# A gated recurrent-attention layer on 8 cores: the combine with the residual done by halves, each half stored on its own, and the weight loads waited for in other groups

## The chip, the cores and the metric

The kernel runs on all 8 cores of one Trainium2 chip. Each core computes one of the 8 sequences of the batch, with all the weights to itself; the cores don't talk to one another. The metric is the time on the device in microseconds (us) of the slowest core, as a median over runs.

## The reference, cut to what matters

```python
xn = _layernorm(x, axis=-1)                        # x: 8 x 4096 x 1024
q = phi(xn @ W_Q.T); k = phi(xn @ W_K.T); v = xn @ W_V.T     # 8 heads of 64, phi = elu + 1
# scan over time: S = g*S + k v^T ; z = g*z + k ; num = S^T q ; den = z.q + EPS
gate = sigmoid(xn @ W_g_w.T + W_g_b)
s = ((num / den) * gate) @ W_O.T
h = square(relu(xn @ W_fc.T)); y = h @ W_proj.T    # 1024 -> 4096 -> 1024
# five steps: mem = 0.9*mem + y - reset ; spk = (mem > 1)
g = silu(mean of the five spikes)
out = x + s * g
```

## The kernel before

A core takes its 4096 tokens in 32 chunks of 128 tokens, two chunks to a supertile, so there are 16 supertiles. The program is unrolled and has no loop on the chip. Weights are loaded once, from float32 in memory to bfloat16 in SBUF, by GpSimd's DMA queue (lines 182 to 189): wq in four pieces, then wk, wv, wg, wo, then the two large ones, fc and pj, of 8 MB each, and behind them the tokens of the first two chunks. TensorE waits for the four pieces of wq before its first transposes, for fc before the first feed-forward matmul (line 707), and for pj before the first projection matmul (line 711).

One supertile goes like this. For each of its two chunks (`cc` 0 and 1): the q, k, gate and v projections, the in-chunk attention and the update of the recurrent state SSB. Then come 32 steps of fc and pj matmuls for both chunks together (`emit_fc`, `emit_pj`), the output projection with wo, and the spike count with its SiLU (`spike_group`), which leaves the factor g in the tile G. In between, the tokens of the next supertile are normalised and transposed into XR.

`emit_combine` ends a chunk: VectorE multiplies the two halves of s (512 columns each, in PSUM) by G into OUTB (the same memory as the tile MEM; line 833), GpSimd adds the tokens from XF (line 842), and SyncE stores the 128x1024 result (line 849). The combine of chunk 0 stands at the end of its supertile. That of chunk 1 is put off (`pending_c1`): it stands in the next supertile, on VectorE between the copies of k into ZP (lines 480, 482) and the copy of v out of PSUM (line 520). The tile VAUG (v times a decay factor; line 525) and the masked attention AT (lines 544, 547) come right behind it, and TensorE's transposes of k (line 564) wait for AT.

Each engine runs its own list in program order. The helper `Eng.op` puts a drain ahead of an instruction where it touches a tile that an earlier one of the same engine wrote; `Eng.wait` puts a wait on another engine's counter or on a DMA's. TensorE starts the first q projection of a supertile once chunk 0's two multiplications are done (line 429, `combine_mul`), because they read its PSUM banks.

Of the kernel before, what the change touches and what calls it, by code (L numbers as in the profile page):

```python
# [13 lines left out]
D = 1024  # L14
FH = 512
# [74 lines left out]
def build_program(T):  # L90
    nch = T // CH
# [49 lines left out]
    OUTB = MEM  # L141
# [39 lines left out]

    for i4 in range(4):
        E_gp.dma(wq[:, i4 * 2 * FH:(i4 + 1) * 2 * FH],
                 wq_d[:, i4 * 2 * FH:(i4 + 1) * 2 * FH], f"lq{i4}")
    for w_sb, w_dr, wkey in [(wk, wk_d, "lk"), (wv, wv_d, "lv"),
                             (wg, wg_d, "lg"), (wo, wo_d, "lo")]:
        E_gp.dma(w_sb[:], w_dr, wkey)
    E_gp.dma(fc[:], fc_d, "wt2")
    E_gp.dma(pj[:], pj_d, "wt3")

# [87 lines left out]

    for i4 in range(4):
        E_pe.wait(E_gp, (f"lq{i4}", 1), dma=True)  # L280
    E_pe.wait(E_v, c_ssb0)
# [122 lines left out]
    combine_mul = {-1: 0, -2: 0}  # L404
    store_cnt = {-1: ("st", 0)}
    c_vtab = E_v.count
# [13 lines left out]
    for sti in range(nst):  # L420
        c0 = sti * ST
        chunks = [c0, c0 + 1]
        for cc, ch in enumerate(chunks):
            qbank, kbank = pb[2], pb[3]
            if sti == 0 and cc == 0:
                for i4 in range(4):
                    E_pe.wait(E_gp, (f"lq{i4}", 1), dma=True)
            if cc == 0:
# [277 lines left out]
        if sti == 0:  # L706
            E_pe.wait(E_gp, ("wt2", 1), dma=True)
        emit_fc(0)
        emit_fc(1)
        if sti == 0:  # L710
            E_pe.wait(E_gp, ("wt3", 1), dma=True)
        for ft in range(1, 32):
# [22 lines left out]
        E_v.wait(E_pe, c_yready)  # L735
        E_v.wait(E_sy, store_cnt.get(c0 - 1, ("st", 0)), dma=True)
        E_v.wait(E_gp, combine_done.get(c0 - 1, 0))
# [82 lines left out]
        def emit_combine(cc, ch, xguard, s_tail, g_tail):  # L820
            if xguard:
                E_gp.wait(E_pe, xguard)
            E_gp.wait(E_gp, combine_done.get(ch - 1, 0))
            xc = E_gp.dma(XF[:], x_tok_d[ch], "xc")
            E_v.wait(E_pe, wo_done[ch])
            E_v.wait(E_sy, store_cnt.get(ch - 1, ("st", 0)), dma=True)
            E_v.wait(E_s, s_tail)
            E_v.wait(E_gp, g_tail)
            sbanks = ((pb[2], "pb2"), (pb[3], "pb3")) if cc == 0 else \
                     ((pb[5], "pb5"), (pb[0], "pb0"))  # L830
            for doh in range(2):
                sb_, sbk = sbanks[doh]
                c_mul = E_v.op(lambda e, doh=doh, cc=cc, sb_=sb_: e.tensor_tensor(  # L833
                    out=OUTB[:, doh * FH:(doh + 1) * FH], in0=sb_[:, 0:FH],
                    in1=G[:, cc * D + doh * FH:cc * D + (doh + 1) * FH],
                    op=ALU.mult),
                    reads=(sbk, "G"), writes=("MEM",), inc=(doh == 1))
            combine_mul[ch] = c_mul
            E_gp.wait(E_gp, xc, dma=True)
            E_gp.wait(E_v, c_mul)  # L840
            for doh in range(2):
                c_comb = E_gp.op(lambda e, doh=doh: e.tensor_tensor(  # L842
                    out=OUTB[:, doh * FH:(doh + 1) * FH],
                    in0=OUTB[:, doh * FH:(doh + 1) * FH],
                    in1=XF[:, doh * FH:(doh + 1) * FH], op=ALU.add),
                    reads=("MEM", "XF"), writes=("MEM",), inc=(doh == 1))
            combine_done[ch] = c_comb
            E_sy.wait(E_gp, c_comb)
            store_cnt[ch] = E_sy.dma(out_d[ch], OUTB[:, 0:D], "st")

# [38 lines left out]
    if pending_c1 is not None:  # L889
        pending_c1()  # L890
        pending_c1 = None
    E_sy.wait(E_sy, store_cnt[nch - 1], dma=True)

# [90 lines left out]
```

How the kernel before makes its waits and increments, by code:

```python
            def run(e, fn=fn):  # L52
                fn(e).then_inc(me.sem, 1)
# [17 lines left out]
        def run(e, d=dst_ap, s=src_ap, key=key):  # L71
            e.dma_start(out=d, in_=s).then_inc(me.dsem[key], 16)
# [3 lines left out]
    def wait(self, other, value, dma=False):  # L76
        if dma:
            key, n = value
            if n <= 0:
                return
            o = other
            self.prog.append(lambda e: e.wait_ge(o.dsem[key], n * 16))
        else:
            if value <= 0:
                return
            o = other
            self.prog.append(lambda e: e.wait_ge(o.sem, value))
```

## Time and profile before

| what | us |
|---|---|
| two timed runs | 2233.82 and 2242.16 |
| their median | 2237.99 |
| the profiled execution | 2056.12 |
| its span, on the slowest core | 2054.6 |
| spans of the 8 cores in it | 2049.5 to 2054.6 |
| mean granted TensorE clock of the cores in it | 0.893 to 0.897 |

The profiled execution is 8% shorter than the timed runs. Times below are microseconds from the start of its span on the slowest core, core 7. DVE is VectorE, ACT ScalarE, POOL GpSimd, PE TensorE, SPq the queue of SyncE. In a row of the timeline the first number is the start, the second the time to the end of the group, and the bracket at the end says how long the engine had been idle before it and what released it.

### The profile page before, as it was taken

The numbers are of one execution on the slowest core, as the hardware profiler recorded it, in microseconds if no ns is written. First come the engines' busy times: TensorE is split into PE (matmuls) and PEld (weight loads), VectorE is DVE, ScalarE is ACT, GpSimd is POOL, SyncE is SP. The second block draws the span as 40 slices with busy tenths as digits, with TensorE's granted clock in tenths as the row PEclk, the third lists the DMA queues.
The fourth block names the chain that finished last, engine by engine and source line by source line (L and its number), as shares of the span: only waits on it lengthen the run. The fifth ranks groups of instructions, "written<-read, shape, count | busy, mean of one in ns | idle before, by whom it ended". The sixth has DMA issues, their size and how long they took to land.

```text
span 2054.6 us, 35605 instructions; the slowest of 8 cores (2049.5 to 2054.6 us)
## 1 busy us (share of the span) xinstructions
PE 1546.3 (75%) x12130; PEld 1032.1 (50%) x12130; DVE 771.6 (38%) x1608; ACT 601.7 (29%) x1241; POOL 255.2 (12%) x846
## 2 busy tenths in 40 slices
PE   0005979878796968879696978879696987879695
PEld 0004646455564646455564645456464645556462
DVE  1003253443425253443525343442525344352533
ACT  1003232323324233333324232322323333332322
POOL 1002011020302011020201102020201102020101
PEclk9998989889898988989798998989798888979898
DMA  9970010110201010010201011020101001020100
GB/s 154 164 124 11 1 37 6 22 22 1 42 1 38 5 37 7 6 37 1 42 1 37 7 21 22 1 42 1 42 1 37 6 6 37 1 42 1 37 1 26
DMA packets 16722, 57.99 MB, mean 28 GB/s; under 512 B 2715, under 2 KB 2724, under 8 KB 15524
## 3 DMA queue, kind: packets, MB, share of 16 engines
q0 software_dynamic: 10912, 38.80, 12.1%
q1 hardware_dynamic: 5636, 16.92, 2.6%
q8 instruction: 103, 1.69, 0.3%
q14 instruction: 71, 0.58, 0.1%
HBM read 77.74 MB, written 16.78 MB: 46 GB/s over the span
## 4 chain that ended last, share of the span: by engine, by line
PE 63%; DVE 12%; issue 6%; ACT 6%; DVEq 5%; another core or an unknown queue 5%; DMA 1%; POOLq 1%; ACTq 0%; SPq 0%; POOL 0%
PE pb L178 63%; DVEq L38 5%; DVE MEM L810 2%; DVE MEM L833 2%; ACT SGN L805 1%; DVE KF L476 1%; DVE AT L547 1%; DVE VT L520 1%; ACT SCRB L472 1%; DMA dls<-dl 1%; ACT KF L470 1%; DVE SGN L776 1%; ACT SGN L771 1%; POOLq L38 1%
## 5 line engine op out<-in xcount | busy, mean ns | idle before, releaser
L178 PE MATMUL pb<-XR,fc_sb 128*128 128x256 bf16 x4096 | 554.3, 281 | 0.0
L178 PE MATMUL pb<-pj_sb,H 128*128 128x512 bf16 x2048 | 532.2, 383 | 6.2 <-DVE H L684 6.1
L178 PEld LDWEIGHTS pb<-XR,fc_sb 128*128 128x128 bf16 x4096 | 412.0, 101 | 162.6 <-issue 3.0
L684 DVE TENSOR_TENSOR H<-H,pb 128x256 bf16<-128x256 bf16 x512 | 215.8, 422 | 660.5 <-ACT H L679 659.6
L679 ACT ACTIVATE H<-pb 128x256 bf16<-128x256 f32 x512 | 197.2, 385 | 738.8 <-PE pb L178 738.8
L178 PEld LDWEIGHTS pb<-pj_sb,H 128*128 128x128 bf16 x2048 | 199.8, 99 | 152.9 <-issue 22.1
L72 POOL DMA_DIRECT2D XF<-x_tok x32 | 18.8, 587 | 1077.3 <-PE pbT L381 1068.2
L381 PE MATMUL pbT<-identb_sb,XF 128*128 128x128 bf16 x256 | 20.2, 224 | 175.0 <-ACT XF L372 173.4
L178 PE MATMUL pb<-XR,wq_sb 128*128 128x128 bf16 x1024 | 112.9, 309 | 45.0 <-DVE MEM L833 45.0
L178 PEld LDWEIGHTS pb<-XR,wq_sb 128*128 128x128 bf16 x1024 | 105.7, 146 | 48.3 <-issue 47.2
L178 PE MATMUL pb<-SGN,identb_sb 128*128 128x512 bf16 x192 | 82.3, 456 | 60.6 <-DVE SGN L776 26.3
L303 ACT ACTIVATE XF<-XT 128x1024 bf16<-128x1024 bf16 x32 | 33.8, 1057 | 290.8 <-DMA XT<-x_tok 281.7
L381 PEld LDWEIGHTS pbT<-identb_sb,XF 128*128 128x128 bf16 x256 | 15.4, 99 | 191.2 <-issue 191.2
L842 POOL TENSOR_TENSOR MEM<-MEM,XF 128x512 f32<-128x512 f32 x64 | 73.5, 1149 | 249.8 <-DVE MEM L833 187.7
L776 DVE TENSOR_SCALAR SGN<-pb 128x512 bf16<-128x512 f32 x96 | 66.2, 690 | 44.9 <-PE pb L178 42.0
L178 PEld LDWEIGHTS pb<-SGN,identb_sb 128*128 128x128 bf16 x192 | 19.4, 101 | 123.3 <-issue 122.9
L178 PE MATMUL pb<-XR,wk_sb 128*128 128x128 bf16 x1024 | 77.8, 246 | 0.0
L178 PEld LDWEIGHTS pb<-XR,wk_sb 128*128 128x128 bf16 x1024 | 75.2, 114 | 0.0
L564 PE MATMUL pbT<-identb_sb,KF 128*128 128x128 bf16 x128 | 13.2, 230 | 79.5 <-DVE AT L547 79.5
L454 DVE SCALAR_TENSOR_TENSOR QF<-pb,SCRB 128x512 bf16<-128x512 f32 x32 | 22.1, 692 | 127.4 <-ACT SCRB L450 127.4
L178 PE MATMUL pb<-wv_sb,XR 128*128 128x512 bf16 x256 | 60.4, 378 | 12.7 <-DVE KF L476 12.7
L178 PE MATMUL pb<-XR,wg_sb 128*128 128x128 bf16 x1024 | 62.3, 219 | 9.8 <-DVE QF L454 9.8
(127 smaller groups left out, 1560.0 us busy)
## 6 DMA issues: line engine op xcount, KB each, us to landing
out<-MEM SPq DMA_DIRECT2D x32, 512.0 KB, 2.9
fc_sb<-fc POOLq DMA_DIRECT2D x1, 8192.0 KB, 84.8
pj_sb<-pj POOLq DMA_DIRECT2D x1, 8192.0 KB, 134.4
XT<-x_tok POOLq DMA_DIRECT2D x32, 256.0 KB, 4.3
XF<-x_tok POOLq DMA_DIRECT2D x32, 256.0 KB, 4.7
wq_sb<-wq POOLq DMA_DIRECT2D x4, 256.0 KB, 9.3
wk_sb<-wk POOLq DMA_DIRECT2D x1, 1024.0 KB, 18.5
wv_sb<-wv POOLq DMA_DIRECT2D x1, 1024.0 KB, 23.7
```

Source lines behind the costliest of these rows:

```text
L38: self.prog.append(lambda e: e.drain())
L178: return e.matmul(out_ap, lhsT_ap, rhs_ap, start=start, stop=stop, tile_position=tp)
L303: E_s.op(lambda e, b=buf: e.activation(XF[:], b[:], AF.Identity, accum_out=st_[:, 0:1]), reads=(key,), writes=("XF",))
L381: c_T = E_pe.op(lambda e, dk=dk: e.transpose(pbT[:, dk * P:(dk + 1) * P], XF[:, dk * P:(dk + 1) * P], identb[:]), reads=("XF", "identb"), ...
L454: c_qf = E_v.op(lambda e: e.scalar_tensor_tensor(out=QF[:], in0=qbank[:, 0:FH], scalar=0.0, in1=SCRB[:], op0=ALU.max, op1=ALU.add), reads= ...
L470: E_s.op(lambda e: e.activation(KF[:], kbank[:, 0:FH], AF.Relu, scale=-1.0), reads=("pb3",), writes=("KF",))
L679: lambda e, b=bank, ft=ft: e.activation(H2[ft % 2][:], b[:, 0:ST * CH], AF.Relu),
L684: lambda e, b=bank, ft=ft: e.tensor_tensor(out=H2[ft % 2][:], in0=H2[ft % 2][:], in1=b[:, 0:ST * CH], op=ALU.mult),
L776: vc = E_v.op(lambda e, bufO=bufO, j=j, c=cO: e.tensor_scalar(out=bufO[:, 0:FH], in0=pb[c["bk"]][:, 0:FH], scalar1=THS[j], scalar2=2.0, op ...
L810: E_v.op(lambda e, c=c, zoff=zoff: e.tensor_scalar(out=c["MB"], in0=c["accb"][:, 0:FH], scalar1=0.05, scalar2=zoff, op0=ALU.mult, op1=ALU. ...
L833: c_mul = E_v.op(lambda e, doh=doh, cc=cc, sb_=sb_: e.tensor_tensor(out=OUTB[:, doh * FH:(doh + 1) * FH], in0=sb_[:, 0:FH], in1=G[:, cc * ...
L842: c_comb = E_gp.op(lambda e, doh=doh: e.tensor_tensor(out=OUTB[:, doh * FH:(doh + 1) * FH], in0=OUTB[:, doh * FH:(doh + 1) * FH], in1=XF[: ...
```

## The change

Four edits. (1) wq is loaded by one DMA and not four, and TensorE waits for that one. (2) pj and fc count on the same semaphore, and TensorE waits for both before its first fc matmul; the later wait for pj is gone. (3) In the combine, each half is multiplied, added and stored before the next half is taken up in the program: GpSimd's first addition waits only for VectorE's first multiplication, and the output goes out in two DMAs of 128x512. (4) Each half's multiplication waits only for the store of the same half of the chunk before; the first instruction behind the feed-forward stage (line 755) waits for both halves' stores.

```diff
-    for i4 in range(4):
-        E_gp.dma(wq[:, i4 * 2 * FH:(i4 + 1) * 2 * FH],
-                 wq_d[:, i4 * 2 * FH:(i4 + 1) * 2 * FH], f"lq{i4}")
-    for w_sb, w_dr, wkey in [(wk, wk_d, "lk"), (wv, wv_d, "lv"),
-                             (wg, wg_d, "lg"), (wo, wo_d, "lo")]:
+    for w_sb, w_dr, wkey in [(wq, wq_d, "lq"), (wk, wk_d, "lk"),
+                             (wv, wv_d, "lv"), (wg, wg_d, "lg"),
+                             (wo, wo_d, "lo")]:
         E_gp.dma(w_sb[:], w_dr, wkey)
     E_gp.dma(fc[:], fc_d, "wt2")
-    E_gp.dma(pj[:], pj_d, "wt3")
+    E_gp.dma(pj[:], pj_d, "wt2")
...
         if sti == 0:
-            E_pe.wait(E_gp, ("wt2", 1), dma=True)
+            E_pe.wait(E_gp, ("wt2", 2), dma=True)
         emit_fc(0)
         emit_fc(1)
-        if sti == 0:
-            E_pe.wait(E_gp, ("wt3", 1), dma=True)
...
-        E_v.wait(E_sy, store_cnt.get(c0 - 1, ("st", 0)), dma=True)
+        for doh_ in range(2):
+            E_v.wait(E_sy, store_half.get((c0 - 1, doh_), (f"st{doh_}", 0)),
+                     dma=True)
...
             E_v.wait(E_pe, wo_done[ch])
-            E_v.wait(E_sy, store_cnt.get(ch - 1, ("st", 0)), dma=True)
             E_v.wait(E_s, s_tail)
             E_v.wait(E_gp, g_tail)
...
+            E_gp.wait(E_gp, xc, dma=True)
             for doh in range(2):
                 sb_, sbk = sbanks[doh]
+                E_v.wait(E_sy, store_half.get((ch - 1, doh), (f"st{doh}", 0)),
+                         dma=True)
                 c_mul = E_v.op(lambda e, doh=doh, cc=cc, sb_=sb_: e.tensor_tensor(
                     out=OUTB[:, doh * FH:(doh + 1) * FH], in0=sb_[:, 0:FH],
                     in1=G[:, cc * D + doh * FH:cc * D + (doh + 1) * FH],
                     op=ALU.mult),
-                    reads=(sbk, "G"), writes=("MEM",), inc=(doh == 1))
-            combine_mul[ch] = c_mul
-            E_gp.wait(E_gp, xc, dma=True)
-            E_gp.wait(E_v, c_mul)
-            for doh in range(2):
+                    reads=(sbk, "G"), writes=("MEM",), inc=True)
+                E_gp.wait(E_v, c_mul)
                 c_comb = E_gp.op(lambda e, doh=doh: e.tensor_tensor(
                     out=OUTB[:, doh * FH:(doh + 1) * FH],
                     in0=OUTB[:, doh * FH:(doh + 1) * FH],
                     in1=XF[:, doh * FH:(doh + 1) * FH], op=ALU.add),
-                    reads=("MEM", "XF"), writes=("MEM",), inc=(doh == 1))
+                    reads=("MEM", "XF"), writes=("MEM",), inc=True)
+                E_sy.wait(E_gp, c_comb)
+                store_half[(ch, doh)] = E_sy.dma(
+                    out_d[ch][:, doh * FH:(doh + 1) * FH],
+                    OUTB[:, doh * FH:(doh + 1) * FH], f"st{doh}")
+            combine_mul[ch] = c_mul
             combine_done[ch] = c_comb
-            E_sy.wait(E_gp, c_comb)
-            store_cnt[ch] = E_sy.dma(out_d[ch], OUTB[:, 0:D], "st")
```

On VectorE, in the second supertile, where the put-off combine of chunk 1 stands between the copies of k and the copy of v, the kernel before has these rows (q_sy_st is the counter of the output's stores, sem_gp, sem_pe and sem_s those of GpSimd, TensorE and ScalarE):

```order
L476 SCALAR_TENSOR_TENSOR KF<-pb,SCRB 128x512 [waits sem_pe,sem_s]
L480 COPY ZP<-KF 64x512
L482 COPY ZP<-KF 64x512
L833 TENSOR_TENSOR MEM<-pb,G 128x512 [waits sem_pe,q_sy_st,sem_s,sem_gp]
L833 TENSOR_TENSOR MEM<-pb,G 128x512
L520 CAST VT<-pb 128x512 [waits sem_pe]
L525 TENSOR_TENSOR VAUG<-VT,KGM 128x8x64
```

and the changed kernel has these:

```order
L472 SCALAR_TENSOR_TENSOR KF<-pb,SCRB 128x512 [waits sem_pe,sem_s]
L476 COPY ZP<-KF 64x512
L478 COPY ZP<-KF 64x512
L831 TENSOR_TENSOR MEM<-pb,G 128x512 [waits sem_pe,sem_s,sem_gp,q_sy_st0]
L831 TENSOR_TENSOR MEM<-pb,G 128x512 [waits q_sy_st1]
L516 CAST VT<-pb 128x512 [waits sem_pe]
L521 TENSOR_TENSOR VAUG<-VT,KGM 128x8x64
```

No instruction of VectorE has moved; the second multiplication has a wait of its own, on the store of the second half. On GpSimd, at the end of the first supertile and the start of the second (both combines), the kernel before has

```order
L72 DMA XF<-x_tok 128x1024 [waits sem_pe]
L842 TENSOR_TENSOR MEM<-MEM,XF 128x512 [waits q_gp_xc,sem_v]
L842 TENSOR_TENSOR MEM<-MEM,XF 128x512
L72 DMA XF<-x_tok 128x1024 [waits sem_pe,sem_gp]
L842 TENSOR_TENSOR MEM<-MEM,XF 128x512 [waits q_gp_xc,sem_v]
L842 TENSOR_TENSOR MEM<-MEM,XF 128x512
L72 DMA XT<-x_tok 128x1024 [waits sem_s]
```

and the changed kernel

```order
L72 DMA XF<-x_tok 128x1024 [waits sem_pe]
L837 TENSOR_TENSOR MEM<-MEM,XF 128x512 [waits q_gp_xc,sem_v]
L837 TENSOR_TENSOR MEM<-MEM,XF 128x512 [waits sem_v]
L72 DMA XF<-x_tok 128x1024 [waits sem_pe,sem_gp]
L837 TENSOR_TENSOR MEM<-MEM,XF 128x512 [waits q_gp_xc,sem_v]
L837 TENSOR_TENSOR MEM<-MEM,XF 128x512 [waits sem_v]
L72 DMA XT<-x_tok 128x1024 [waits sem_s]
```

Here too the order stands; the wait on VectorE (sem_v), which covered both multiplications ahead of the first addition, is split, and each addition waits for its own half.

## Rows read from the trace of the kernel before

**Rows 1.** The page: its span, and the engines' shares of the chain that ended last.

```profile
span 2054.6 us, 35605 instructions; the slowest of 8 cores (2049.5 to 2054.6 us)
...
PE 63%; DVE 12%; issue 6%; ACT 6%; DVEq 5%; another core or an unknown queue 5%; DMA 1%; POOLq 1%; ACTq 0%; SPq 0%; POOL 0%
```

**Rows 2.** Timeline of the start: wq's four issues and the first tokens' arrival.

```profile
1.54 2.29 POOL L72 DMA_DIRECT2D wq_sb<-wq  x4 [0.86 <-POOLq L94]
...
142.40 1.06 ACT L303 ACTIVATE XF<-XT 128x1024 bf16<-128x1024 bf16 x1 [102.68 <-DMA XT<-x_tok]
```

**Rows 3.** Waits: waiter <- what was waited for: us in total, times, longest.

```profile
PE pbT L564 <- DVE AT L547: 79.5, 32, 2.7
...
DVE MEM L833 <- DMA out<-MEM: 5.9, 1, 5.9
```

**Rows 4.** Timeline of the second supertile, around the combine of chunk 1.

```profile
293.50 1.46 DVE L833 TENSOR_TENSOR MEM<-pb,G 128x512 f32<-128x512 f32 x2
294.87 0.69 DVE L520 CAST VT<-pb 128x512 bf16<-128x512 f32 x1
...
295.27 1.14 POOL L842 TENSOR_TENSOR MEM<-MEM,XF 128x512 f32<-128x512 f32 x1 [6.50 <-DVE MEM L833]
295.63 1.07 DVE L525 TENSOR_TENSOR VAUG<-VT,KGM 128x512 bf16<-128x512 bf16 x1
296.56 1.15 POOL L842 TENSOR_TENSOR MEM<-MEM,XF 128x512 f32<-128x512 f32 x1 [0.15 <-issue]
296.62 0.68 DVE L544 TENSOR_TENSOR AT<-pb,DMASK 128x512 bf16<-128x512 f32 x1
...
297.98 0.42 DVE L552 TENSOR_TENSOR QF<-QF,GQF 128x512 bf16<-128x512 bf16 x1
...
298.32 0.38 PE L564 MATMUL pbT<-identb_sb,KF 128*128 128x128 bf16 x4 [2.61 <-DVE AT L547]
```

**Rows 5.** Timeline of the end of the first supertile, around the combine of chunk 0.

```profile
281.42 0.68 DVE L390 COPY XR<-pbT 128x1024 bf16<-128x1024 bf16 x1
282.20 1.46 DVE L833 TENSOR_TENSOR MEM<-pb,G 128x512 f32<-128x512 f32 x2
...
283.91 3.57 PE L178 MATMUL pb<-XR,wq_sb 128*128 128x128 bf16 x32 [3.30 <-DVE MEM L833]
285.13 1.15 POOL L842 TENSOR_TENSOR MEM<-MEM,XF 128x512 f32<-128x512 f32 x1 [3.37 <-DMA XF<-x_tok]
...
288.20 0.57 POOL L72 DMA_DIRECT2D XF<-x_tok  x1 [0.54 <-POOL MEM L842]
```

**Rows 6.** The tile VAUG: durations in ns of its instructions, shortest/median/longest.

```profile
L525 DVE TENSOR_TENSOR VAUG<-VT,KGM x32: 429/430/1076, 178.0 to 1955.0; 128x512 bf16<-128x512 bf16 x32
```

**Rows 7.** VectorE's timeline in the third supertile, the combine of chunk 1.

```profile
409.97 0.69 DVE L833 TENSOR_TENSOR MEM<-pb,G 128x512 f32<-128x512 f32 x1
411.11 0.69 DVE L833 TENSOR_TENSOR MEM<-pb,G 128x512 f32<-128x512 f32 x1 [0.44 <-issue]
...
412.47 1.08 DVE L525 TENSOR_TENSOR VAUG<-VT,KGM 128x512 bf16<-128x512 bf16 x1
```

**Rows 8.** Timeline of the end of the program, from the combine of chunk 30.

```profile
2040.95 1.14 POOL L842 TENSOR_TENSOR MEM<-MEM,XF 128x512 f32<-128x512 f32 x1 [101.93 <-DVE MEM L833]
...
2043.93 0.57 POOL L72 DMA_DIRECT2D XF<-x_tok  x1 [0.54 <-POOL MEM L842]
...
2049.15 1.14 POOL L842 TENSOR_TENSOR MEM<-MEM,XF 128x512 f32<-128x512 f32 x1 [4.65 <-DMA XF<-x_tok]
```

**Rows 9.** DMA issues: KB each, median us from issue to landing.

```profile
out<-MEM SPq DMA_DIRECT2D x32, 512.0 KB, 2.9
```

**Rows 10.** Line 755: durations in ns, first and last start.

```profile
L755 DVE TENSOR_SCALAR MEM<-pb x16: 692/692/693, 262.1 to 2020.2; 128x512 f32<-128x512 f32 x16
```

**Rows 11.** Two supertiles, L755 to L755: length, busy (x) PE PEld DVE ACT POOL, PEclk.

```profile
614.29:730.70 116.41, 96.51 (x758) 64.47 (x756) 47.73 (x97) 36.94 (x76) 15.54 (x52) 0.88 0.10 19
...
1433.18:1551.95 118.77, 98.31 (x759) 64.92 (x758) 47.70 (x97) 36.98 (x76) 15.69 (x52) 0.87 0.09 19
```

More of the change, by code:

```diff
@@ L277, in build_program @@
                 reads=("SCRB", "G128B"), writes=("GDEC",), inc=(p_ == 3 and r_ == 1))
-    for i4 in range(4):
-        E_pe.wait(E_gp, (f"lq{i4}", 1), dma=True)
+    E_pe.wait(E_gp, ("lq", 1), dma=True)
     E_pe.wait(E_v, c_ssb0)
@@ L404, in build_program @@
     combine_mul = {-1: 0, -2: 0}
-    store_cnt = {-1: ("st", 0)}
+    store_half = {}
     c_vtab = E_v.count
@@ L425, in build_program @@
             if sti == 0 and cc == 0:
-                for i4 in range(4):
-                    E_pe.wait(E_gp, (f"lq{i4}", 1), dma=True)
+                E_pe.wait(E_gp, ("lq", 1), dma=True)
             if cc == 0:
@@ L891, in build_program @@
         pending_c1 = None
-    E_sy.wait(E_sy, store_cnt[nch - 1], dma=True)
+    E_sy.wait(E_sy, store_half[(nch - 1, 0)], dma=True)
+    E_sy.wait(E_sy, store_half[(nch - 1, 1)], dma=True)
     for E in (E_pe, E_v, E_s, E_sy, E_gp):
```

## The prediction

> **What bounds the kernel now.** I read the page first, then the chain that ended last. TensorE holds 63% of that chain and VectorE 12% [rows 1], so an edit on VectorE or GpSimd matters only where TensorE waits for it. I then read the start, the waits, and the two stretches of a supertile in which a combine stands. Over the 15 stretches from one supertile's line 755 to the next, a supertile takes 117.2 us ((2020.2 - 262.1) / 15, from the first and last start of that line) [rows 10]; two of them show how far they differ [rows 11].
>
> At the start the engines wait for the load queue: ScalarE's first statistics begin at 142.40, after 102.68 us of idleness, when the first tokens land [rows 2]. These are queued behind pj, so pj has landed by then. At the combine of chunk 0 TensorE has been idle 3.30 us and starts right behind the second multiplication, 283.91 against 282.20 + 1.46 = 283.66 [rows 5]. At the combine of chunk 1 VectorE works without a pause and TensorE stands for 2.61 us until AT is there [rows 4]; over all chunks this wait is 79.5 us [rows 3]. So what shortens VectorE's list between the multiplications and AT shortens the supertile.
>
> **The loads (edits 1 and 2).** The wait for pj ahead of the first fc matmul costs 0: the matmul lies behind the first tokens, and these behind pj. The queue issues wq in 2.29 us [rows 2] and would need about a quarter of that for one DMA; the issues behind it come 1.7 us earlier. But all issues are done within the first 10 us, and the same bytes then keep the queue busy until the tokens land. I take 0. Bounds: -1.7 us if all of the earlier issue were to show at 142.40, +1.7 us if one large piece were to start that much later than four small ones.
>
> **The combine of chunk 0.** The two multiplications run as before. The additions there start at 285.13, released by XF's landing and not by VectorE [rows 5], so splitting VectorE's wait moves neither. Only the first half's store starts earlier, by one addition. SyncE issues twice as many stores, with nothing else in its queue. XF for chunk 1 is issued behind the second addition, 288.20, as before.
>
> **The combine of chunk 1.** Here GpSimd had waited 6.50 us for VectorE, so XF had landed and VectorE's signal decides [rows 4]. Count from the first multiplication, t = 0 at 293.50. Before: the second multiplication ends at 1.46, the first addition starts 0.31 later, at 1.77, and ends at 2.91; VAUG starts at 2.13 and lasts 1.07, to 3.20; the second addition starts at 3.06; AT starts at 3.12. VAUG takes 430 ns in most of its 32 instances and 1.07 us where an addition lies across it [rows 4, 6]; that is the case in all 15 combines of chunk 1. It was held up 0.64 us, and ended 0.29 after the addition.
>
> After: the first multiplication ends at 0.69, so the first addition starts at 0.69 + 0.31 = 1.00 and ends at 2.14. The second can follow 1.29 behind the first (296.56 - 295.27), at 2.29. VAUG wants to start at 2.13, with at most a hundredth of the first addition left and the second not begun. So it runs in 0.43, to 2.56. AT starts at 2.48, and TensorE's transposes as much earlier: a gain of 0.64 us. QF (line 552), also a multiplication of two SBUF tiles, starts 1.36 behind AT, at 3.84; the second addition, even if VAUG holds it until 2.56, is over at 3.71. Nothing new collides.
>
> In the third supertile the second multiplication comes 0.45 us late [rows 7]. There the second addition can start at 2.29 as well, but VAUG wants to start at 2.50 and would wait for 3.44; with the same 0.29 it ends at 3.73, where it ended at 3.58. That is +0.15 us, once. Sum over the 15: 14 x -0.64 + 0.15 = -8.8 us.
>
> The Trainium skill (SBUF — State Buffer, "SBUF: two separate sides") says that VectorE and GpSimd share a pair of ports under an exclusive lock, held for the whole instruction by whichever starts first, and that on VectorE's side operations with two SBUF inputs or in a 2-port mode need it. The rows agree for VAUG, which has two SBUF inputs, 1.07 against 0.43 us, and for AT, which reads PSUM and stays at 0.68 beside an addition. The rule also speaks against this change: it moves an addition next to work that it hadn't touched. By it nothing is lost on the second multiplication, which reads PSUM.
>
> **Added waits.** A wait stands between the two multiplications (31 times with something to wait for) and one more ahead of line 755 (15 times). The stores that they name have landed long before, 2.9 us after issue [rows 9]; only at the end of the program had a multiplication waited for a store, once, 5.9 us [rows 3]. For the instruction alone: the multiplications behind four waits start 0.10 us after XR's copy ends (282.20 against 282.10), where the drained pair of v's copy and VAUG leaves 0.07 (295.63 against 294.87 + 0.69) without a wait [rows 4, 5]. So a wait costs about a hundredth. I take 0.02 x 46 = +0.9 us; bounds 0 and 0.06 x 46 = 2.8.
>
> **The end.** From 2040.95 on the chain is additions, XF's DMA, additions, store [rows 8]. The first addition starts 0.77 earlier, at 2040.18 (the second multiplication's own 0.69 and the step to it), the second ends as much earlier, and with it XF's issue at 2043.93 and the additions at 2049.15. That is -0.77. The last store is half as large and starts after its own addition: up to another 0.5 less. I take -1.0; bounds -0.5 and -1.5. In a sentence of its own: the Trainium skill (DMA: Bandwidth & Descriptors, from its fit of about 2.0 us plus bytes over 436 GB/s) would make a 512 KB store 3.2 us where the row has 2.9, and an estimate of 2.6 for half of it, so that halving a store saves little and the fixed part is paid twice; here both are hidden but for the last.
>
> **Sum.** 0 - 8.8 + 0.9 - 1.0 = -8.9 us against the profiled execution: 2056.1 becomes 2047.2, 0.4% less. The runs shown have a median of 2237.99, 181.9 us above that execution, and no row tells where those lie. The held-up VAUG is not TensorE work, so I carry the sum over in microseconds and not in per cent: 2238.0 - 8.9 = 2229.1. About 2% is what a measurement of this kernel can tell from no change; the forecast is inside it.
>
> **The rivals.**
>
> *The gain is given back by the clock.* The mean granted clock of a supertile is 0.87 to 0.90, TensorE changes between its two levels several times in each, and supertiles with the same work take 116.41 or 118.77 us [rows 11]. Shortening a wait shifts where the changes fall. If TensorE then stood at 1.2 GHz a little longer, 0.6 us a supertile would be gone: 2238. For it speaks a spread four times the gain; against it that the 15 supertiles of the trace already see the changes fall at many places, and only 2 of them take over 118 us, so that a mean should move little. It can also go the other way, as far as -1 us more a supertile, 2229 - 15 = 2214.
>
> *The second addition gets in ahead of VAUG: slower.* It can start at 2.29, and VAUG wants to at 2.13; 0.16 us decides. If the copy of v comes 0.2 us or more late, because its matmuls on TensorE are late, or if the step between the additions shrinks with the split wait, then VAUG waits for 3.44 and ends at 3.73 instead of 3.20: +0.53 x 15 = 8.0, with waits and end 8.0 + 0.9 - 1.0 = +7.9, 2246. For it speaks the third supertile, where a delay of 0.45 us is enough; against it that in the other 14 the copy follows the multiplications without idle time, as it does in the second supertile [rows 4].
>
> *The change doesn't reach the path.* Were the first addition not released earlier, because XF lands later than 1.00 in the timed runs (issued at 288.20, it would be there by 293.42, if it takes the 5.22 us that it takes at the end of the program, 2043.93 to 2049.15, and it is wanted at 294.50) [rows 5, 8], only the waits and the end would be left: +0.9 - 1.0 = -0.1, 2238.
>
> **How the numbers follow.** Chances: the forecast's mechanism with its whole gain 0.55; given back or not reached 0.24; the addition ahead of VAUG 0.14; a larger gain through the clock 0.07. The low end: forecast 2229, less 15 for the clock, 1.7 for the loads, and the 8 us between the two runs shown for what is not in the profiled execution: about 2204. The high end: 2246 and 1.7 for loads, 1.9 for waits, together 2250. All cases lie within 2% of 2238 (2193 to 2283), so no change that can be measured has 0.90; 0.06 remains for faster and 0.04 for slower, for the 8% between the profiled execution and the runs, which nothing here explains.
>
> **What would show it.** Right: VAUG at 0.43 us in 29 to 31 of 32 instances, TensorE's longest wait for AT near 2.0 instead of 2.6 us, additions of chunk 1's combine starting 1.00 us behind its first multiplication, the first statistics still at about 142 us, and a mean supertile of 116.6 us. Wrong: VAUG over 1 us in most combines with its end at 3.7 (the rival); VAUG short and the supertile still 117.2 (the clock); the start later than 144 us; or a multiplication waiting for a store anywhere but at the end.

## The result, and the profile after

The changed kernel takes 2039.16 us (median of 9 runs), the kernel before 2056.60 (median of 6). The ratio is 0.9916, with a 95% interval from 0.9905 to 0.9928: 17.4 us less, within the 2% that were set as no change. The forecast was 2229.1, with a range from 2204 to 2250, and a gain of 8.9 us. The two runs shown ahead of it, 2233.82 and 2242.16, were disturbed ones and are not among these six; undisturbed, the kernel before takes the time of its profiled execution.

The page after, for core 4, its slowest, to be read against [rows 1]:

```profile
span 2036.3 us, 35578 instructions; the slowest of 8 cores (2030.8 to 2036.3 us)
...
PE 63%; DVE 11%; issue 6%; another core or an unknown queue 6%; DVEq 6%; ACT 6%; POOLq 1%; ACTq 0%; DMA 0%; POOL 0%
```

The shares of the chain hardly move; a page doesn't show an edit of this size. The timeline of the second supertile does, around the combine of chunk 1 [rows 4]:

```profile
293.94 1.48 DVE L831 TENSOR_TENSOR MEM<-pb,G 128x512 f32<-128x512 f32 x2
294.94 1.14 POOL L837 TENSOR_TENSOR MEM<-MEM,XF 128x512 f32<-128x512 f32 x1 [5.67 <-DVE MEM L831]
295.33 0.68 DVE L516 CAST VT<-pb 128x512 bf16<-128x512 f32 x1
...
296.08 0.43 DVE L521 TENSOR_TENSOR VAUG<-VT,KGM 128x512 bf16<-128x512 bf16 x1
296.26 1.26 POOL L837 TENSOR_TENSOR MEM<-MEM,XF 128x512 f32<-128x512 f32 x1 [0.17 <-issue]
296.43 0.68 DVE L540 TENSOR_TENSOR AT<-pb,DMASK 128x512 bf16<-128x512 f32 x1
...
298.12 0.38 PE L560 MATMUL pbT<-identb_sb,KF 128*128 128x128 bf16 x4 [1.96 <-DVE AT L543]
```

The first addition starts 1.00 us behind the first multiplication, VAUG at 2.14 and takes 0.43, AT starts at 2.49, and TensorE waits 1.96 instead of 2.61 us. The second addition takes 1.26 and not 1.15 us: now it is the one that waits, for VAUG. That is the whole of VAUG's group [rows 6], and the waits on AT [rows 3], after:

```profile
L521 DVE TENSOR_TENSOR VAUG<-VT,KGM x32: 428/429/775, 178.6 to 1938.2; 128x512 bf16<-128x512 bf16 x32
```

```profile
PE pbT L560 <- DVE AT L543: 70.7, 32, 2.7
```

8.8 us less are waited for AT, the very sum of the forecast (-8.8); on the mean of all 8 cores it is 8.9. But the first and the last start of the copy behind the feed-forward stage [rows 10] are now

```profile
L751 DVE TENSOR_SCALAR MEM<-pb x16: 691/691/692, 262.6 to 2003.8; 128x512 f32<-128x512 f32 x16
```

so 15 supertiles take 1741.2 us instead of 1758.1, 16.9 us less on this pair of cores. On the mean of all 8 cores a supertile took 117.17 us and takes 116.07, 1.10 less; the start is 0.28 us shorter and what follows the last such copy 1.4 us. Together 0.3 + 16.5 + 1.4 = 18.2, against 18.1 between the mean spans.

Where in a supertile do the 1.10 us come? I took the start of each of VectorE's instructions behind this copy, as a mean over cores and supertiles. The changed kernel is 0.18 us later at the first multiplication of chunk 1's combine and 0.46 earlier at AT; that is VAUG. It is 0.71 earlier where the feed-forward stage's first product starts, and 1.11 earlier two products later. From there on it stays. So 0.4 us appears within 4 us of a stage in which nothing was changed. The rows below are from the view of stretches, from the start of that stage's first product on VectorE to the start of its fourth, of 15 supertiles; the columns are length, busy time (and instructions) of PE, PEld, DVE, ACT and POOL, PEclk, DMA. Before, on core 7, three of them and the sum:

```profile
440.55:446.75 6.20, 6.20 (x34) 3.59 (x33) 1.26 (x3) 1.16 (x3) 2.50 (x13) 0.76 0.00 1
...
675.28:680.24 4.96, 4.96 (x34) 3.15 (x33) 1.27 (x4) 1.16 (x3) 2.72 (x14) 0.97 0.00 0
...
908.01:914.29 6.28, 6.28 (x34) 3.71 (x33) 1.26 (x3) 1.16 (x3) 2.70 (x14) 0.75 0.01 3
...
sum 83.38, PE 83.21 PEld 50.46 DVE 18.96 ACT 17.34 POOL 34.39; mean PE 5.55 PEld 3.36 DVE 1.26 ACT 1.16 POOL 2.29
```

After, on core 4:

```profile
439.93:444.96 5.03, 4.98 (x33) 3.21 (x33) 1.27 (x4) 1.15 (x3) 2.34 (x12) 0.94 0.01 2
...
903.50:908.84 5.34, 5.18 (x33) 3.39 (x33) 1.26 (x3) 1.15 (x3) 2.69 (x14) 0.89 0.01 3
...
sum 77.13, PE 75.38 PEld 48.99 DVE 18.96 ACT 17.29 POOL 35.95; mean PE 5.03 PEld 3.27 DVE 1.26 ACT 1.15 POOL 2.40
```

Before, TensorE still stood at 1.2 GHz for a part of these 34 matmuls in most supertiles (0.75, 0.76; 0.74 to 0.86 in ten of the 15), and they took 5.5 to 6.4 us; where it hardly did (0.97), 4.96. After (0.86 to 1.00), the low level reaches less far in. 83.38 - 77.13 = 6.25 us, 0.42 a supertile: the part that the forecast lacks. That it is the clock's was first only a reading; the experiments are there to test it.

### The profile page after: what moved, and what is told of

Same layout as the page of the kernel before. It is cut to its first block, busy times and chain, and to the rows that moved or that the text cites. A ratio compares the mean times of both kernels' runs of the same rounds, so it can differ in the third digit from the quotient of the medians.

```text
span 2036.3 us, 35578 instructions; the slowest of 8 cores (2030.8 to 2036.3 us)
## 1 busy us (share of the span) xinstructions
PE 1527.5 (75%) x11970; PEld 1032.1 (51%) x12130; DVE 762.2 (37%) x1608; ACT 599.9 (29%) x1241; POOL 254.9 (13%) x843
## 4 chain that ended last, share of the span: by engine, by line
PE 63%; DVE 11%; issue 6%; another core or an unknown queue 6%; DVEq 6%; ACT 6%; POOLq 1%; ACTq 0%; DMA 0%; POOL 0%
PE pb L178 63%; DVEq L38 6%; DVE MEM L806 2%; ACT SGN L801 1%; DVE KF L472 1%; DVE AT L543 1%; DVE MEM L831 1%; ACT SCRB L468 1%; ACT KF L466 1%; DVE SGN L772 1%; ACT SGN L767 1%; DVE VT L516 1%; POOLq L38 1%; DVE QF L450 1%
## 5 line engine op out<-in xcount | busy, mean ns | idle before, releaser
L178 PE MATMUL pb<-pj_sb,H 128*128 128x512 bf16 x1936 | 509.6, 379 | 12.5 <-DVE H L680 5.1
L178 PE MATMUL pb<-XR,wk_sb 128*128 128x128 bf16 x1024 | 82.8, 254 | 0.0
L178 PEld LDWEIGHTS pb<-XR,wk_sb 128*128 128x128 bf16 x1024 | 80.4, 119 | 0.0
L178 PE MATMUL pb<-wv_sb,XR 128*128 128x512 bf16 x224 | 53.5, 378 | 20.2 <-DVE KF L472 20.2
L444 ACT ACTIVATE QF<-pb 128x512 bf16<-128x512 f32 x32 | 19.1, 597 | 164.3 <-PE pb L178 164.3
```

The lines of the kernel that those rows point to most:

```text
L178: return e.matmul(out_ap, lhsT_ap, rhs_ap, start=start, stop=stop, tile_position=tp)
```

## The experiments

Theory A: all of the gain comes from VAUG being free, 0.62 us directly, and the rest because the feed-forward stage then meets TensorE at 2.4 GHz sooner. Rival B: the rest comes from another edit, the halved stores above all. Results are ratios to the kernel before with 95% intervals; a supertile is the mean over 8 cores and 15 supertiles of the profiled execution. The runs were made on four chips, each with runs of the kernel before beside them, whose spans there were 2052.2, 2054.5, 2054.4 and 2055.3 us on the mean. So two supertiles from different chips can differ by 0.2 us without a cause in the kernel; the ratios, each against its own chip's runs, are free of that.

**The loads alone.**

```diff
-    E_gp.dma(pj[:], pj_d, "wt3")
+    E_gp.dma(pj[:], pj_d, "wt2")
...
-            E_pe.wait(E_gp, ("wt2", 1), dma=True)
+            E_pe.wait(E_gp, ("wt2", 2), dma=True)
```

(and wq in one DMA.)

> The kernel before with the load edits alone (wq in one DMA, fc and pj on one semaphore, both waited for before the first fc matmul). Both theories: no gain, 2057 us within 2 us, first line-755 copy on the mean of the cores at 260.5 within 1.5 us, supertile 117.2 us. If the start were worth something, it would show here as more than 2 us.

Measured: 1.000 (0.999 to 1.0009), supertile 117.20, first copy at 260.24 against 260.54. The loads are worth nothing that can be measured, as both said.

**Only GpSimd's wait split.**

```diff
-            E_gp.wait(E_v, c_mul)
             for doh in range(2):
+                E_gp.wait(E_v, c_mul)
                 c_comb = E_gp.op(lambda e, doh=doh: e.tensor_tensor(
```

(in one loop with the multiplication; the store stays whole.)

> The kernel before, only GpSimd's wait split: the first addition waits for the first multiplication alone; one store of 128x1024 as before, loads as before. Theory A (all of the supertile's 1.10 us comes from VAUG no longer held up: 0.62 us directly, the rest by TensorE's clock, which is back at 2.4 GHz sooner at the start of the feed-forward stage): VAUG 0.43 us, supertile 116.1 us, total 2040 us within 1.5. Rival B (VAUG gives 0.62 us and the rest comes from the halved stores or another edit): supertile 116.55, total 2047 us.

Measured: 0.9944 (0.9932 to 0.9956), supertile 116.33. That is between the two: 0.84 of the 1.10 us. VAUG tells why. It is held up in 16 of 120 combines (in the changed kernel in 1, before in 116). Eight of the 16 are in the third supertile, one on each core; on core 5:

```profile
408.75 1.14 POOL L840 TENSOR_TENSOR MEM<-MEM,XF 128x512 f32<-128x512 f32 x1 [4.90 <-DVE MEM L834]
408.89 0.69 DVE L834 TENSOR_TENSOR MEM<-pb,G 128x512 f32<-128x512 f32 x1 [0.46 <-issue]
...
410.04 1.15 POOL L840 TENSOR_TENSOR MEM<-MEM,XF 128x512 f32<-128x512 f32 x1 [0.15 <-issue]
410.25 1.22 DVE L525 TENSOR_TENSOR VAUG<-VT,KGM 128x512 bf16<-128x512 bf16 x1
```

This is the step that was forecast for the third supertile, and the mechanism of the second rival: the second multiplication is 0.46 us late, the second addition gets in 0.21 us ahead of VAUG, and VAUG waits for its end. The other eight are in combines whose first addition starts late, for XF. The whole store, issued right before XF's load, lets it land 4.7 us after its issue; halved stores, 3.9:

```profile
XF<-x_tok POOLq DMA_DIRECT2D x32, 256.0 KB, 4.7
```

is the median's row in the kernel before, and in the changed kernel

```profile
out<-MEM SPq DMA_DIRECT2D x64, 256.0 KB, 2.1
...
XF<-x_tok POOLq DMA_DIRECT2D x32, 256.0 KB, 3.9
```

These medians are over the loads of both combines; for those of chunk 1's combine alone, over all cores, the means are 4.8 us before and 4.1 after. Supertiles with VAUG free took 116.16 us in this run, nearly the changed kernel's 116.07; those with it held 117.47.

**Only the store halved.**

```diff
-            store_cnt[ch] = E_sy.dma(out_d[ch], OUTB[:, 0:D], "st")
+                store_half[(ch, doh)] = E_sy.dma(
+                    out_d[ch][:, doh * FH:(doh + 1) * FH],
+                    OUTB[:, doh * FH:(doh + 1) * FH], f"st{doh}")
```

> The kernel before, only the output stored in two halves, each behind its own addition, with the halves' waits on VectorE; both additions still wait for both multiplications. Theory A: VAUG still 1.07 us in the combines of chunk 1, supertile 117.2, total 2056 us within 1.5. Rival B: supertile about 116.7, total about 2049 us.

Measured: 1.001 (1.000 to 1.002), supertile 117.40, VAUG held in 119 of 120. Alone, the halved store brings nothing, and rival B falls in its plain form. It helps only together with the split wait, by having XF there in time; that accounts for eight of the 16 combines above. Why the second multiplication of the third supertile isn't late in the changed kernel either isn't shown: with the store halved alone it isn't late, but with VAUG moved (below) it is again, on every core.

**A delay put back.** A memset on VectorE between VAUG and AT, in the changed kernel, in three lengths:

```diff
             vaug_done[ch] = c_vaug
+            if cc == 0 and sti > 0:
+                E_v.op(lambda e: e.memset(DLY[:], 0.0))
```

> The changed kernel with one memset of 128x720 bf16 on VectorE between VAUG and AT in each combine of chunk 1, which puts back about the 0.62 us that VAUG lost. Theory A (the clock answers to where VectorE's list lets TensorE go on): supertile back to 117.1 to 117.2 us, total 2055 us within 2. Rival B: supertile 116.07 + 0.62 = 116.7 us, total 2048.5 us.

> The changed kernel with a memset of 128x340 bf16 on VectorE between VAUG and AT in each combine of chunk 1: about half the delay of the run with 128x720, which moved AT by 0.76 us and the supertile by 1.17. Theory A (delays at this place cost more than their length, because the low level of the clock then reaches into the feed-forward stage): AT later by 0.4, supertile 116.07 + 0.4 x 1.55 = 116.7, total 2048 us. Rival B (a delay costs its length): 116.45, total 2044.5 us. Rival C (a step: nothing until some point, then all): 116.1 or 117.2.

> The changed kernel with a memset of 128x520 bf16 between VAUG and AT, a delay of about 0.55 us, between that of 0.37 us (supertile 116.15) and that of 0.76 (117.24). Theory A' (the clock holds the supertile at about 116.05 as long as VectorE's list ends early enough, and lets go of it beyond a point): the length is over 116.8 or under 116.3, or both kinds of supertile are mixed, with a standard deviation above 0.5. Rival (a delay costs its length from 116.07): 116.6, with a standard deviation of 0.3, total 2047.

Measured:

- 128x720, which moves AT by 0.76 us: 1.0001 (0.9991 to 1.001), supertile 117.24, so 1.17 us for 0.76.
- 128x520, 0.56: 0.9967 (0.9954 to 0.9981), supertile 116.89, 0.82 more, standard deviation 0.54.
- 128x340, 0.37: 0.995 (0.992 to 0.998), supertile 116.15 in the profiled execution, only 0.08 more. Of its ten timed runs seven take 2040.6 to 2045.4 us and three 2060.6 to 2067.2; in these three, two to four cores of one die alone are longer, with a granted clock down to 0.88, and the other cores take 2034 to 2042 us as in the seven. I read the kernel from the seven: their median of 2043.6 is 0.992 of the kernel before, next to the changed kernel's 0.9916. Theory A's 1.55 times the delay, 116.7, is missed here as well.

So a delay costs between a fifth and one and a half times its length, by where the stage that follows meets the clock. Rival B, and every theory in which a delay costs its length, is refuted at this place. That nothing is lost up to some point and all beyond it is too simple as well: 0.56 us cost 0.82 and 0.76 us 1.17. The standard deviation of 0.54 isn't a sign of two kinds of supertile: it is 0.59 in the kernel before and 0.51 with the longest delay.

**The same delay at another place.**

```diff
         E_v.wait(E_pe, c_T)
+        if ch > 1 and cc == 1:
+            E_v.op(lambda e: e.memset(DLY[:], 0.0))
```

> The changed kernel with the same memset of 128x720 bf16, but on VectorE ahead of the last copy into XR at the end of the spike stage, before TensorE begins the projections. Theory A (what counts is the distance between the projections and the feed-forward stage, which this leaves alone): the delay costs its length, 0.6 to 0.76, supertile 116.7 to 116.85, total 2050 us. Rival D (any delay of the supertile costs about 1.5 times its length, because the whole supertile runs in step with the clock's changes): supertile 117.2, total 2056 us.

Measured: 0.9946 (0.9931 to 0.9961), supertile 116.72: 0.65 us in the profiled execution, for a delay that moves the first q projection by 0.64. VAUG was held in 9 of 120 supertiles there; those with it free took 116.57, 0.50 more. By the ratios, 0.0030 apart, it is 0.4 us a supertile. So ahead of the projections a delay costs its length or less. Rival D falls.

**VAUG freed in another way.** In the kernel before, `pending_c1` issues only the multiplications, and the additions and the store of chunk 1 wait behind the copies into ZP; the store is whole.

```diff
-                pending_c1()
-                gp_guard["g"] = combine_done[c0 - 1]
+                adds_c1 = pending_c1()
...
+            if cc == 0 and adds_c1 is not None:
+                adds_c1(c_qz)
+                gp_guard["g"] = combine_done[c0 - 1]
             E_pe.wait(E_v, c_at)
```

> The kernel before, unsplit, one store; only GpSimd's two additions of the put-off combine wait until VectorE has made its second copy into ZP, behind AT and QF. They are later than before, not earlier, and VAUG is free of them. Theory A (all of the gain comes of VAUG not being held, however that is got): VAUG 0.43 us in all, supertile 116.1, total 2039.5 us plus about 1 for the end, 2041. Rival B (the gain needs the earlier addition or store): 2047 or more. The tokens' load behind the additions comes 3.4 us later; both theories take it as hidden.

Measured: 1.0151 (1.0132 to 1.017, from two runs), slower, supertile 118.98, though VAUG is free in all. The load of the next tokens stands behind the additions in GpSimd's queue and isn't hidden, as I had taken it to be:

```profile
309.65 1.06 ACT L303 ACTIVATE XF<-XT 128x1024 bf16<-128x1024 bf16 x1 [12.43 <-DMA XT<-x_tok]
...
312.29 0.58 ACT L449 ACTIVATE QF<-pb 128x512 bf16<-128x512 f32 x1
```

ScalarE waits for these tokens, and the activation of q for chunk 1 stands behind them in its list; on the mean of cores and supertiles it starts 1.8 us later in the supertile than in the kernel before. So I issued that load ahead of the additions:

```diff
                 adds_c1 = pending_c1()
+                if sti + 1 < nst:
+                    load_xt(c0 + 2)
```

> The earlier run with the additions behind the copies into ZP, but with the next tokens' load issued ahead of the additions, so that ScalarE's statistics no longer stand in front of the q activations of chunk 1. VAUG is free, no store is split and no addition is earlier than in the kernel before. Theory A (VAUG's 0.62 us and the clock's share on top, however VAUG is freed): supertile 116.05 to 116.2, total 2040 us within 2. Rival B (the gain needs the halves): 116.55 or more, 2047 us or more.

Measured: 0.9959 (0.9945 to 0.9974), supertile 116.66: faster than before without any half stored or added earlier, but not by 1.10. AT is as early as it should be. Then one of the additions lies across another small operation of VectorE, the cast to RECB of 128x8 elements, which takes 0.17 us alone and 0.66 on the mean of these combines:

```profile
301.63 1.15 POOL L855 TENSOR_TENSOR MEM<-MEM,XF 128x512 f32<-128x512 f32 x1 [0.15 <-issue]
...
302.05 0.76 DVE L611 CAST RECB<-REC 128x8 bf16<-128x8 f32 x1
```

Half a microsecond is held back there, and the list is 0.26 us, not 0.71, earlier at the feed-forward stage. It then ends 0.50 earlier.

**VAUG out of the way.** It is taken away behind VT and stands behind the copy of k's transposes.

```diff
             c_ktok = E_v.op(lambda e: e.tensor_copy(out=KF[:], in_=pbT[:, 0:FH]),
                             reads=("pbT",), writes=("KF",), inc=True)
+            c_vaug = E_v.op(lambda e: e.tensor_tensor(out=vaug3, in0=vt3, in1=kg3,
+                                                      op=ALU.mult),
+                            reads=("VT", "KGM"), writes=("VAUG",), inc=True)
```

> The changed kernel with VAUG moved on VectorE behind the copy of k's transposes, in all chunks, into idle time of 1.3 us. Theory A: AT starts 0.34 us sooner in chunk 1 and 0.1 to 0.15 sooner in chunk 0 (where it then waits for its matmul), so 0.45 to 0.5 us a supertile directly, and by the clock between 0.2 less and 0.3 more: 2039 - 7.5 = 2031.5 us, between 2027 and 2035. Rival: the additions now lie beside QF, which also reads two SBUF tiles and is held up as VAUG was: 2036 us or more.

Measured: 0.9899 (0.9884 to 0.9914), supertile 116.05, so 2036 us if the kernel before takes 2057, and not 2031.5: theory A's range was missed. The rival's number came, but not by its reason: QF was held up in 3 of 120 combines. VAUG is free in all, here on the slowest core:

```profile
L591 DVE TENSOR_TENSOR VAUG<-VT,KGM x32: 428/429/431, 183.0 to 1940.7; 128x512 bf16<-128x512 bf16 x32
```

The list is 1.23 us earlier than before at the feed-forward stage, where the changed kernel's is 0.71, and the supertile is hardly shorter: 0.02 us in the profiled execution, about 0.2 by the ratios, whose intervals overlap. The half microsecond is lost by the clock, and at the same place: between the stage's first and fourth product TensorE stands at 1.2 GHz for 1.77 us on the mean, against 0.83 in the changed kernel, and this stretch takes 5.60 us instead of 5.15.

The kernels so far in one table, by how much earlier than before VectorE starts the feed-forward stage's first product and how much shorter the supertile is. The last column is the time that TensorE stands at 1.2 GHz between the stage's first and fourth product, as a mean over cores and supertiles (1.51 us in the kernel before):

| kernel | first product | supertile | at 1.2 GHz |
|---|---|---|---|
| store halved | -0.11 | -0.23 | 1.83 |
| delay 0.76 | -0.02 | -0.07 | 1.61 |
| delay 0.56 | 0.20 | 0.28 | 1.30 |
| additions behind, load ahead | 0.26 | 0.50 | 0.94 |
| delay 0.37 | 0.50 | 1.01 | 0.39 |
| wait split alone | 0.67 | 0.84 | 1.27 |
| changed kernel | 0.71 | 1.10 | 0.83 |
| VAUG moved | 1.23 | 1.12 | 1.77 |

Up to 0.7 us, what is gained ahead of that stage brings up to twice as much, and in the one kernel beyond it next to nothing more. The last column orders the rest: where it is shorter than before, the supertile gains more than the list, and where it is longer, less.

**TensorE kept busy where it waits.** Extra matmuls into the bank pb6, which is idle there; they add nothing to the result.

```diff
+    def fill(n):
+        for _ in range(n):
+            mm(pb[6][:, 0:FH], identb[:], KGM[:, 0:FH], True, True,
+               reads=("identb", "KGM"), writes=("pb6",))
...
+            fill(7 + cc)
             E_pe.wait(E_v, c_at)
```

(and 10 behind the last transposes of the spike stage, 1 to 5 at other waits; they are 47 a supertile, not 64 as the expectation has it.)

> The changed kernel with 64 extra matmuls of 128x512 a supertile into the idle PSUM bank pb6, put where TensorE waits (10 before the first q projection, 7 or 8 before the transposes of k, 1 to 5 at six other waits), so that TensorE falls less often to 1.2 GHz. Theory A (part of the change's gain is the clock's): low level well below the 26 us of a supertile, perhaps 12, so a shorter supertile by several us, 110 to 113, total 1945 to 1995 us; and beside the next run, the filled kernel before, a difference of about the 0.62 us that VAUG gives: 9 to 11 us in all. Rival: the fillers only delay what stands behind them and the clock stays: 2060 us or more.

> The kernel before with the same extra matmuls. Theory A: 9 to 11 us slower than the filled changed kernel, where without fillers the two differ by 17.8; supertile longer by 0.6, not 1.1. Rival B (the whole 1.1 us of a supertile comes of the change's own waits): 17 us or more between the two.

Measured: the changed kernel filled, 0.9657 (0.9636 to 0.9678), supertile 112.60, 1988.3 us; the kernel before filled, 0.9739 (0.972 to 0.9759), supertile 113.74, 2004.9 us. A supertile has 6 us at 1.2 GHz instead of 26. This beats both kernels, by more than the change did. But the two differ by 16.7 us and not by 9 to 11: this part of theory A's expectation missed. The supertiles, made shorter, uncover waits that had been covered. In both filled kernels the first addition now waits for XF, and so VAUG is held in 73 of 120 combines of the changed kernel and in 19 of the kernel before, the reverse of the pair without extra matmuls; its being free can't be what this pair differs by. The put-off multiplication of the kernel before waits for the whole store, and AT starts at the same point of the supertile in both (31.8 us). Then ScalarE's activation of q for chunk 1, behind the tokens' load, comes 1.15 us later in the kernel before, which is the whole difference of the supertiles, 1.14. These rows of waits are of the kernel before, filled:

```profile
POOL MEM L854 <- DMA XF<-x_tok: 108.2, 26, 5.7
...
DVE MEM L845 <- DMA out<-MEM: 13.4, 9, 5.8
```

The store had been waited for once, 5.9 us [rows 3]. So this pair doesn't tell the theories apart. The next one fills only chunk 1's attention and leaves the rest as it was.

```diff
+            if cc == 1:
+                fill(8)
             E_pe.wait(E_v, c_at)
```

> The changed kernel with extra matmuls only in chunk 1's attention (8 before the transposes of k, 2, 3 and 1 at the next three waits), so that TensorE is at 2.4 GHz when the feed-forward stage begins. Theory A (0.4 us of a supertile's gain is the low level reaching less far into that stage): low stretch at 54 to 62 us of the supertile gone, supertile about 113 us; total 1992 us within 8; and 12 us less than the next run, 0.7 us a supertile, all of it there before the stage begins.

> The kernel before with the same extra matmuls in chunk 1's attention. Theory A: 12 us more than the run before this one, 2004 us within 8, a supertile 0.7 us longer. Rival B (the change's own waits or DMAs give the rest): 17 to 18 us more, 1.1 us a supertile, with a further 0.4 us after the feed-forward stage has begun.

Measured: 0.9859 (0.9844 to 0.9874) and 0.9914 (0.9894 to 0.9934); supertiles 115.36 and 115.98. The second is from two runs. The medians are 2029.95 and 2041.5 us, 11.5 apart where 12 was expected. The supertiles differ by 0.62 us, 0.59 of it there when the feed-forward stage begins, and 0.02 is added behind. The same 15 stretches as above, one of them and the sum, the changed kernel filled so and the kernel before filled so:

```profile
440.24:445.28 5.04, 4.22 (x27) 2.69 (x29) 1.17 (x5) 0.85 (x3) 2.34 (x12) 1.00 0.01 2
...
sum 74.80, PE 63.18 PEld 41.28 DVE 17.63 ACT 12.91 POOL 34.67; mean PE 4.21 PEld 2.75 DVE 1.18 ACT 0.86 POOL 2.31
```

```profile
440.71:445.75 5.04, 4.28 (x28) 2.69 (x29) 1.17 (x5) 0.85 (x3) 2.80 (x15) 1.00 0.01 2
...
sum 74.93, PE 64.08 PEld 41.17 DVE 17.62 ACT 12.92 POOL 38.19; mean PE 4.27 PEld 2.74 DVE 1.17 ACT 0.86 POOL 2.55
```

With TensorE at 2.4 GHz in all 30 of them (1.00), the difference of 6.25 us is gone (0.13), and with it the remainder of the gain. That settles theory A: in this stage, the remainder is the clock's. The level of both missed: I had expected supertiles of 113 us. With TensorE at 2.4 GHz the second product follows the first by 0.34 us instead of 1.5 to 1.6, so TensorE is ahead there and VectorE's list sets when the stage begins; in the stretch only 0.16 us a supertile was to be had in the changed kernel (77.13 - 74.80) and 0.56 in the one before (83.38 - 74.93).

**The tokens' load ahead, in the filled kernel.**

```diff
             xc = E_gp.dma(XF[:], x_tok_d[ch], "xc")
+            if cc == 1 and ch + 3 < nch:
+                load_xt(ch + 3)
```

> The changed kernel filled everywhere, with the load of the next tokens issued right behind that of XF and ahead of the two additions. Theory: ScalarE's statistics, which wait for these tokens in front of the q activation of chunk 1, come 2 us earlier, the q activation is no longer late; supertile 0.3 to 0.8 us shorter than 112.6, total 1976 to 1984 us. Rival: the second load makes XF later and VAUG is held in more supertiles: 1988 us or more.

Measured: 0.9709 (0.9678 to 0.974), supertile 113.38, 0.78 longer than without it. Neither was right. VAUG is held in only 4 of 120, where the filled changed kernel has it held in 73, but because the additions come later still: the first starts 4.1 us behind the first multiplication on the mean, and not 2.3. It then lies, or the second does, across a copy into ZP (in 90 of the 112 combines with the second load, against 25 without it), and the chain behind it starts later. XF lands 0.6 us later, at 2.5 us. That isn't what the addition starts by: in all 112 it starts 0.22 us behind the landing of the second load, and at least 1.4 us behind XF's, though the program makes it wait for XF alone. Why, no run shows. In the first of them on core 4:

```profile
289.15 1.15 POOL L852 TENSOR_TENSOR MEM<-MEM,XF 128x512 f32<-128x512 f32 x1 [0.17 <-issue]
```

```profile
289.34 1.11 DVE L559 COPY ZP<-QF 64x512 bf16<-64x512 bf16 x1
```

The copy takes 0.29 alone. An addition on GpSimd held up, in these runs, products, copies and casts of VectorE that read SBUF alone; moving it moves the victim.

## Why the prediction was wrong

**The level.** The step "I carry the sum over" put 181.9 us on top of the profiled execution, because the two runs shown lay there. No such step was there to carry: this alone put the time outside the range: 2047.2, the sum against the profiled execution, is 8 us from the result, and 2229.1 is 190. The text noted that no row told where the 181.9 us lay, and gave no case to their not being the kernel's; the six further runs of the kernel before, 2055.8 to 2058.7, show that they weren't.

**VAUG (14 x -0.64 + 0.15).** The mechanism was right to a hundredth: additions from 1.00, VAUG at 2.14 for 0.43, AT at 2.49, forecast 1.00, 2.13, 0.43 and 2.48; over all cores VAUG was held in 1 of 120 combines instead of 116. The wait for AT fell by 8.8 us. The third supertile's +0.15 didn't come in the changed kernel, whose second multiplication isn't late there; with the split wait alone it came, on every core. What was mis-sized is the passage from the list to the supertile, which the forecast took as one to one. Forecast was a supertile of 116.6 us, 0.6 less; measured is 116.07, 1.10 less: 0.71 at the start of the feed-forward stage and 0.39 in its first 4 us, by the clock. So the forecast gain of 8.9 us came out as 17 to 18.

**The rivals.** "The gain is given back by the clock" had the right place but the wrong main sign: I gave 0.07 to a larger gain through the clock, with a bound of 1 us a supertile, and this is what came, by 0.4 to 0.5. It rested on an average that "should move little", and the first product's distance to the end of the low level wasn't looked at; the 15 stretches above could have been asked for before. The addition ahead of VAUG was seen in the split wait alone. "The change doesn't reach the path", because XF lands late, was seen there too, in a few supertiles. Its arithmetic used one landing; the median of the kernel before was 4.7 us, and the halved store makes it 3.9. I had cost the halved store at nothing but its last.

**The rest.** Loads 0: right (1.000). Added waits +0.9: the pair of multiplications went from 1.46 to 1.48 us, as the hundredths assumed; on the whole no cost shows. The end -1.0: 1.4 measured. The estimate of 2.6 us for half a store was too long; the rows have 2.1. There the halves show plainly, since now both multiplications wait for their own half's store:

```profile
2027.71 0.69 DVE L831 TENSOR_TENSOR MEM<-pb,G 128x512 f32<-128x512 f32 x1 [3.36 <-DMA out<-MEM]
2029.52 0.69 DVE L831 TENSOR_TENSOR MEM<-pb,G 128x512 f32<-128x512 f32 x1 [1.12 <-DMA out<-MEM]
2031.50 1.14 POOL L837 TENSOR_TENSOR MEM<-MEM,XF 128x512 f32<-128x512 f32 x1 [3.62 <-DMA XF<-x_tok]
```

XF's wait is 3.62 us instead of 4.65 [rows 8].

**Open.** Whether the halved store alone really makes a supertile longer, by 0.23 us in the profiled execution where the ratio's interval begins at 1.000; what decides, from kernel to kernel, how far TensorE's low level reaches into the feed-forward stage, since with the delay of 0.37 us it is there for less time (0.39 us) than in the changed kernel itself (0.83); and why the addition waits for a load that its program doesn't name.

## What to carry to other kernels

Where TensorE changes its level within a repeated stretch, the price of an edit ahead of a dense stage isn't the time that it takes off the list: ask the view of stretches, stage by stage, how the granted clock stands at the start of the next dense stage and how widely that stage's length varies. Keeping TensorE busy in its waits, with matmuls into an idle bank, took 2.6% off either kernel, three times what the edit did. And an addition on GpSimd should be placed by which of VectorE's operations it lies across, and its neighbours' loads should be followed through their queues before it is moved.

## What the runs showed of the hardware

- One GpSimd addition of 128x512 held up, on VectorE, a multiplication of two SBUF tiles (0.43 to 1.07 and 1.22 us), a copy between SBUF tiles (0.29 to 1.11) and a cast of 128x8 elements in SBUF (0.17 to 0.76), and nowhere one that reads PSUM: in the put-off combines of all runs the multiplications by G, the copy of v and AT took at most 0.69 us. It is itself held by them, 1.26 against 1.15 us. The Trainium skill (SBUF — State Buffer, "SBUF: two separate sides") has this as an exclusive lock for the whole instruction; these rows agree, and add that an operation of 0.17 us pays as much as a long one.
- A delay of 0.37 us on the path cost 0.08 and one of 0.76 cost 1.17 at the same place; one of 0.64 at another place cost 0.65 in the profiled execution and 0.4 by the ratios. What it cost beyond or below its length was TensorE's time at 1.2 GHz in the next 5 us: 0.39 us after the delay of 0.37, 1.61 after that of 0.76.
- Matmuls that compute nothing, 47 a supertile, made either kernel 2.6% faster (0.9739 for the kernel before; 0.9657 / 0.9916 for the changed one): the mean granted clock of the changed kernel's slowest core rose from 0.896 to 0.973.
- A store of 256 KB landed 2.1 us after issue and one of 512 KB 2.9 [rows 9], so the second half, issued when the whole would have been, is down 0.8 us before it; XF's load for chunk 1's combine, issued right behind, landed 0.7 us sooner after its issue (4.1 against 4.8).
- A GpSimd addition that its program makes wait for one load started 0.22 us behind the landing of a second one, issued right behind the first and on the same queue, in 112 of 112 cases.
